# One pass over 122-query tiles for modulation, norms, attention and projection, with two products folded into weights

**Trace summary.** One profiled execution on the slowest core, in us unless ns is written; L12 is line 12 of the kernel. 1 busy time (PEld: TensorE's weight loads), 2 busy tenths in 40 slices (PEclk: granted clock), 3 DMA queues, 4 the chain that ended last, 5 costly groups with the idle time before them and its releaser, 6 DMA issues.

```text
span 2664.3 us, 27020 instructions; the slowest of 8 cores (2641.9 to 2664.3 us)
## 1 busy us (share of the span) xinstructions
PE 2175.0 (82%) x10115; PEld 1005.0 (38%) x10296; DVE 983.8 (37%) x1509; ACT 554.8 (21%) x893; POOL 142.5 (5%) x257
## 2 busy tenths in 40 slices
PE   3431657787756663999999999999999999999998
PEld 0120323333322221444444444444444444444443
DVE  0256233443333676665555400100000000015995
ACT  0011012222220221433333220211202112031231
POOL 5201001101000000000000000000000000000000
PEclk7655787767755776999999999999999999999999
DMA  9512325534422223442331420000000000144771
GB/s 133 76 56 66 41 40 103 94 73 101 96 49 48 87 89 81 132 166 97 125 111 80 158 95 32 5 28 9 24 32 5 28 9 24 41 149 142 247 243 63
DMA packets 98251, 218.26 MB, mean 82 GB/s; under 512 B 23623, under 2 KB 64839, under 8 KB 90062
## 3 DMA queue, kind: packets, MB, share of 16 engines
q0 software_dynamic: 51280, 92.31, 16.8%
q1 hardware_dynamic: 46846, 124.23, 13.5%
HBM read 198.70 MB, written 80.74 MB: 105 GB/s over the span
## 4 chain that ended last, share of the span: by engine, by line
PE 59%; issue 1%; DVE 0%; DMA 0%; DVEq 0%; ACT 0%; POOL 0%; POOLq 0%; ACTq 0%
PE bank L1083 17%; PE bank L1062 17%; PE bank L1119 8%; PE bank L1020 8%; PE bank L1043 8%; PE bank L1032 1%; DMA reg_h<-se_t 0%; PE bank L1100 0%; PE bank L1129 0%; DVE reg_a L1198 0%; DVE nmx L1176 0%; DVE m_run L1183 0%; DVEq L1188 0%; PE bank L1093 0%; DVE reg_s L1208 0%
## 5 line engine op out<-in xcount | busy, mean ns | idle before, releaser
L1340 ACT ACTIVATE reg_h<-bank 128x512 bf16<-128x512 f32 x256 | 152.7, 597 | 706.5 <-PE bank L1062 706.5
L1219 DVE TENSOR_TENSOR reg_e<-bank,gb_rep 128x512 bf16<-128x512 f32 x56 | 36.1, 686 | 690.3 <-PE bank L1083 690.3
L1020 PE MATMUL bank<-xn_fm,reg_h 128*128 128x512 bf16 x1005 | 227.5, 382 | 14.7 <-DVE reg_h L1170 13.7
L1083 PE MATMUL bank<-xn_tm,reg_h 128*128 128x512 bf16 x1002 | 224.9, 379 | 1.1
L1083 PE MATMUL bank<-reg_a,reg_h 128*128 128x512 bf16 x1005 | 224.9, 379 | 1.0
L1043 PE MATMUL bank<-reg_a,xn_tm 128*128 128x512 bf16 x994 | 222.1, 379 | 2.0 <-DVE reg_s L1208 0.5
L1062 PE MATMUL bank<-reg_s,reg_f 128*128 128x512 bf16 x1003 | 221.4, 379 | 1.5 <-DVE reg_s L1208 0.4
L1062 PE MATMUL bank<-reg_s,xn_fm 128*128 128x512 bf16 x1004 | 221.3, 379 | 1.0
L1020 PEld LDWEIGHTS bank<-xn_fm,reg_h 128*128 128x128 bf16 x1024 | 100.4, 98 | 135.5 <-issue 17.2
L1062 PEld LDWEIGHTS bank<-reg_s,xn_fm 128*128 128x128 bf16 x1024 | 99.9, 98 | 121.4 <-issue 0.6
L1083 PEld LDWEIGHTS bank<-xn_tm,reg_h 128*128 128x128 bf16 x1024 | 100.0, 98 | 121.0
(11 more groups left out here) (192 smaller groups left out, 2383.0 us busy)
## 6 DMA issues: line engine op xcount, KB each, us to landing
L_sp<-reg_h SPq DMA_DIRECT2D x32, 1024.0 KB, 3.9
xn_tm<-L_sp SPq DMA_DIRECT2D x20, 1024.0 KB, 13.3
se_st<-slot_embeds POOLq DMA_DIRECT2D x32, 512.0 KB, 4.9
w_bf<-w POOLq DMA_DIRECT2D x32, 512.0 KB, 7.0
wsl<-wmod POOLq DMA_DIRECT2D x96, 128.0 KB, 6.6
xst<-x SPq DMA_DIRECT2D x16, 512.0 KB, 3.5
xrs<-x SPq DMA_DIRECT2D x16, 512.0 KB, 4.4
x_sp<-x2b POOLq DMA_DIRECT2D x16, 512.0 KB, 5.1
```

The lines of the kernel that those rows point to most:

```text
L1020: mm = e.matmul(bank[nb][:, 0:512], se_g[(i // 4) % 2][:, c:c + 128], xn_fm[:, j * N + nb * 512:j * N + (nb + 1) * 512], start=(j == 0), s ...
L1083: mm = e.matmul(bank[4 + 2 * (t % 2) + half][:, 0:512], reg_h[:, hc * 512 + st * 128:hc * 512 + (st + 1) * 128], w2_at(hc, half), start=(h ...
L1340: e.activation(reg_h[:, hc * 512:(hc + 1) * 512], bank[u % 4][:, 0:512], AF.Gelu).then_inc(h_act, 1)
```

**Starting point.**

| | us |
|---|---|
| time, median of 3 runs (2664.82 to 2669.24) | 2666.41 |
| time of the profiled execution | 2665.81 |
| its span on the slowest core, core 0 | 2664.3 |
| spans of the eight cores | 2641.9 to 2664.3 |
| TensorE matmul busy | 2175.0 (82%) |
| VectorE busy | 983.8 (37%) |
| ScalarE busy | 554.8 (21%) |
| GpSimd busy | 142.5 (5%) |

**Reference program.**

```python
mod = (silu(c) @ wmod).reshape(8, 6, 1, 1024)
sa, ca, ga, sb, cb, gb = (mod[:, i] for i in range(6))
ga = (2 * (ga >= 0) - 1) * maximum(abs(ga), 0.25)      # gb likewise
h = layernorm(x) * (1 + ca) + sa
q, k, v = split_heads(h @ w_qkv)                       # 8 heads of 128
q_phi = elu(q @ proj) + 1                              # 64 features; k_phi likewise
s = q_phi . k_phi, for the 7 keys at positions n-3 .. n+3
out = (s @ v) / (s.sum(-1) + 1e-8)
x = x + ga * (out @ w_out + b_out)
h = layernorm(x) * (1 + cb) + sb
xn, se = rms_norm(h, gamma_x), rms_norm(slot_embeds, gamma_slot)   # 4096 slots, 8 experts
logits = xn @ se.T
slots = softmax(logits, over tokens).T @ xn
processed = gelu(slots @ w1) @ w2                      # hidden 4096
x = x + gb * (softmax(logits, over slots) @ processed)
```

**Change tried.** The four blocks of the front part become one block, "front". The features are computed from `wqk`, the product of the q and k weights with `proj`, with the layernorm's factor (1 + ca) folded in, so q and k themselves are never formed; each of the 4 blocks of 512 tokens takes 8 units of 8 matmuls. Likewise (1 + ca) goes into the weight of v and ga into w_out, and the shift sa becomes a bias row. Only sa and ca of the modulation are computed first; ga, cb and sb come later in the same block, and gb in moe. v is computed for 17 windows of 128 keys. A loop of 21 steps then takes 17 tiles of at most 122 queries, whose keys all lie in one such window, and at each step does part of the features, the scores of one tile, its denominators by a matmul with ones, its weighted sum in feature layout, the projection of an earlier 128-token tile, and the second norms and transposes of a still earlier one. Square roots and reciprocals are exp(log) on ScalarE, and min/add/scale passes over tiles go to GpSimd. Most of the slot embeddings' squares and all casts of w1 and w2 move into the logits loop of moe. The host lays out the weights in the order in which they are read. The diff below is cut to the loops and the functions that carry them; the old blocks, which it removes, are left out.

```diff
...
+def nq(i):
+    return QT if i < NA - 1 else N - QT * (NA - 1)
+
...
+def ks(i):
+    return 0 if i == 0 else (N - 128 if i == NA - 1 else QT * i - 3)
+
...
+            def _(e):
+                e.dma_start(proj_bf[:], dr["proj"][:]).then_inc(proj_in, 16)
+                for h in range(2):
+                    e.dma_start(ca_w[:, h * 4096:(h + 1) * 4096], dr["wmod"][1, h]
+                                ).then_inc(ca_in[h], 16)
+                for h in range(2):
+                    e.dma_start(sa_w[h][:, 0:4096], dr["wmod"][0, h]).then_inc(sa_in[h], 16)
+                for p in range(4):
+                    e.dma_start(wvo[:, p * 2048:(p + 1) * 2048],
+                                dr["wv"][:, p * 2048:(p + 1) * 2048]).then_inc(wv_in[p], 16)
+                for p in range(4):
+                    e.dma_start(wkT[:, p * 2048:(p + 1) * 2048],
+                                dr["wkT"][:, p * 2048:(p + 1) * 2048]).then_inc(wk_in, 16)
+                e.wait_ge(col_mm, 1)
...
+                def phi_min(u):
+                    e.wait_ge(e_ok, u + 1)
+                    e.tensor_scalar(e_t[u % 2], e_t[u % 2], 1.0, 0.0, ALU.min, ALU.max
+                                    ).then_inc(em_ok, 1)
+
+                def add_gab(t):
+                    if t == 0:
+                        e.wait_ge(gab_ok, 1)
+                    e.wait_ge(xr_in[t % 4], 16 * (t // 4 + 5))
+                    e.tensor_tensor(xr[t % 4][:], xr[t % 4][:], gab[:], ALU.add
+                                    ).then_inc(xg_ok, 1)
+
...
+                def to_xn(t):
+                    e.wait_ge(xs_ok, t + 1)
+                    e.tensor_scalar(v_at(t, 0, D), h_t[t % 2], xs[:, t:t + 1], 1.0,
+                                    ALU.mult, ALU.mult).then_inc(xn_ok, 1)
+
...
+                def fold(u):
+                    grp, j = u // 8, u % 8
+                    src = wqT if grp else wkT
+                    if j == 0:
+                        e.wait_ge(wq_in if grp else wk_in, 64)
+                    if u >= 2:
+                        e.wait_ge(u_ev, u - 1)
+                    for h in range(H):
+                        c = j * D + h * 128
+                        mm = e.matmul(fb[6 + u % 2][:, h * 64:(h + 1) * 64], src[:, c:c + 128],
+                                      proj_bf[:], start=True, stop=True)
+                    mm.then_inc(f_mm, 1)
...
+                def row_mod(key, w, ready, count):
+                    no = G_NO[key]
+                    e.wait_ge(ready, count)
+                    e.wait_ge(g_ev, no - 2)
+                    for kk in range(DJ):
+                        mm = e.matmul(fb[no % 3][:, 0:512], silu_rep[:, kk * 128:(kk + 1) * 128],
+                                      w[:, kk * 512:(kk + 1) * 512],
+                                      start=(kk == 0), stop=(kk == DJ - 1))
+                    mm.then_inc(g_mm, 1)
...
+                for i in range(NA):
+                    values(i)
+                    if i + 2 < NT:
+                        turn_n(i + 2)
+                    if i == 5:
+                        e.wait_ge(bv_ok, 2)
+                    if 7 <= i < 15:
+                        bias(2 * (i - 7))
+                        bias(2 * (i - 7) + 1)
+                    if 6 <= i < 14:
+                        fold(2 * (i - 6))
+                        fold(2 * (i - 6) + 1)
+                e.wait_ge(v_ev, 2 * NA)
+                e.wait_ge(wqk_ok, 8)
+                for u in range(8):
+                    if u == 4:
+                        e.wait_ge(wqk_ok, 16)
+                    qk(0, u)
+                for h in range(2):
+                    row_mod(("ga", h), ga_w[h], ga_in[h], 16)
+                e.wait_ge(k_in, 112)
+                for s in range(NS):
+                    if s < 12:
+                        qk(s // 4 + 1, 2 * (s % 4))
+                        qk(s // 4 + 1, 2 * (s % 4) + 1)
+                    if s < 4:
+                        row_mod(("cs", s), cs_w, cs_in, 16 * (s + 1))
+                    if s < NA:
+                        scores(s)
+                    if 1 <= s <= NA:
+                        denom(s - 1, 0)
+                        weighted(s - 1)
+                    if 3 <= s < 3 + NT:
+                        project(s - 3, 0)
+                    if 1 <= s <= NA:
+                        denom(s - 1, 1)
+                    if 3 <= s < 3 + NT:
+                        project(s - 3, 1)
+                    if s >= 5:
+                        turn_xn(s - 5)
...
+                def phi(b, u):
+                    no = G_NO[("qk", b, u)]
+                    e.wait_ge(em_ok, 8 * b + u + 1)
+                    if u < 4:
+                        dst = kphi[:, u * N + b * 512:u * N + (b + 1) * 512]
+                    else:
+                        c = (u - 4) * 1024 + (b % 2) * 512
+                        dst = qphi[:, c:c + 512]
+                    e.scalar_tensor_tensor(dst, fb[no % 3][:, 0:512], b1_col[:, u:u + 1],
+                                           e_t[(8 * b + u) % 2], ALU.add, ALU.max
+                                           ).then_inc(g_ev, 1)
...
+                def mask_s(i):
+                    e.wait_ge(sc_mm, i + 1)
+                    w = nq(i)
+                    mk = mask[:, kind(i) * QT:kind(i) * QT + w].unsqueeze(1).broadcast_to(
+                        [128, 4, w])
+                    for par in range(2):
+                        tt = e.tensor_tensor(
+                            s_sb[i % 2][:, par * 4 * w:(par + 1) * 4 * w]
+                            .rearrange("p (f n) -> p f n", n=w),
+                            fb[4 + par][:, 0:4 * w].rearrange("p (f n) -> p f n", n=w),
+                            mk, ALU.mult)
+                    tt.then_inc(sc_ev, 1)
...
+                def project_evict(t, half):
+                    no = G_NO[("p", t, half)]
+                    e.wait_ge(g_mm, no + 1)
+                    if half == 0:
+                        e.wait_ge(xg_ok, t + 1)
+                    xh = xr[t % 4][:, half * 512:(half + 1) * 512]
+                    e.scalar_tensor_tensor(xh, fb[no % 3][:, 0:512], 1.0, xh, ALU.mult, ALU.add,
+                                           accum_out=psum2[:, 2 * t + half:2 * t + half + 1]
+                                           ).then_inc(g_ev, 1)
...
+                for s in range(NS):
+                    t1, t2 = s - 4, s - 5
+                    if 0 <= t1 < NT:
+                        e.wait_ge(g_ev, G_NO[("p", t1, 1)] + 1)
+                        e.tensor_scalar(m2[:, t1:t1 + 1], psum2[:, 2 * t1:2 * t1 + 1],
+                                        psum2[:, 2 * t1 + 1:2 * t1 + 2], 1.0 / D,
+                                        ALU.add, ALU.mult).then_inc(m2_ok, 1)
+                    if t2 >= 0:
+                        e.wait_ge(sqh_ok, t2 + 1)
+                        e.tensor_scalar(qh[:, t2:t2 + 1], qh[:, t2:t2 + 1], QTINY, None, ALU.max
+                                        ).then_inc(mx_ok, 1)
+                    if 0 <= t1 < NT:
+                        e.wait_ge(m2_ok, t1 + 1)
+                        e.scalar_tensor_tensor(a_t, xr[t1 % 4][:], m2[:, t1:t1 + 1], cbr[:],
+                                               ALU.subtract, ALU.mult).then_inc(a_ok, 1)
+                        e.wait_ge(sqx_ok, t1 + 1)
+                        e.scalar_tensor_tensor(nv[:, t1:t1 + 1], m2[:, t1:t1 + 1],
+                                               m2[:, t1:t1 + 1], qx[:, t1:t1 + 1],
+                                               ALU.mult, ALU.subtract).then_inc(nv_ok, 1)
+                    if s < 12:
+                        phi(s // 4 + 1, 2 * (s % 4))
+                    if 0 <= t1 < NT:
+                        e.wait_ge(r2_ok, t1 + 1)
+                        e.wait_ge(a_ok, t1 + 1)
+                        if t1 >= 2:
+                            e.wait_ge(xn_ok, t1 - 1)
+                        e.scalar_tensor_tensor(h_t[t1 % 2], a_t, r2[:, t1:t1 + 1], sbr[:],
+                                               ALU.mult, ALU.add).then_inc(h_ok, 1)
+                    if s < 12:
+                        phi(s // 4 + 1, 2 * (s % 4) + 1)
+                    if s < NA:
+                        mask_s(s)
+                    if s < 4:
+                        cs_evict(s)
+                    if s in (1, 2):
+                        fold_out(2 * s - 2)
+                        fold_out(2 * s - 1)
+                    if 3 <= s < 3 + NT:
+                        project_evict(s - 3, 0)
+                    if 1 <= s <= NA:
+                        out_evict(s - 1)
+                    if 3 <= s < 3 + NT:
+                        project_evict(s - 3, 1)
...
+                def phi_exp(b, u):
+                    no = G_NO[("qk", b, u)]
+                    n = 8 * b + u
+                    if n >= 2:
+                        e.wait_ge(g_ev, G_NO[("qk", (n - 2) // 8, (n - 2) % 8)] + 1)
+                    e.wait_ge(g_mm, no + 1)
```

(189 more changed lines are left out.)

1274 lines of the change are left out of this document (564 added, 710 removed).

**Forecast.** The prediction took waits between engines and blocks to bound the front part. Its new pieces summed to 470 us for 1066, 596 less; with 6 us paid in moe, 2666 - 590 gave about 2076 us, range 2010 to 2180.

**Outcome.** Run time went down by 25.6%.

The kernel after takes 1984.07 us, the median of 10 runs, against 2668.26 us for the kernel before on the same chips. The ratio is 0.7436, with a 95% interval of 0.7427 to 0.7444: 684 us less. The forecast was 2076 us with a range from 2010 us, so the kernel came out faster than the range allowed. In some executions of either kernel one die ran at a lower granted clock and the time was longer, up to 2312.68 us for the kernel after; the ratios, and the times given for the experiments, leave those out. Each experiment is compared in two ways: its time with 1984 us, and its ratio to the kernel before on the same chip with 0.7436. The chips differ by some microseconds (the kernel before took 2668 to 2677 us), so the two ways do too.

What follows compares the result with a forecast made beforehand.

Steps and rivals of the forecast that it cites:

- what bounds the front part: Front part, 1066 us before: no engine is full, so waits between engines and between blocks bind it; the change removes them.
- all but the front part stays: From the logits on: 1598 us with TensorE at full rate, which the change hardly touches.
- the 256 matmuls: Front part: matmuls of the q and k work, removed by the change along with the waits.
- the price of the values: Values in the front part: 17 windows of 16 matmuls, 7 us each, 120 us in all.
- the loop: The 21 steps in the front part: 12 us for 12 full steps, 9 for the 9 others, 225 us.
- The start: Beginning of the front part: 4 modulation slabs and v's weight, 53 us, and some 20 us of start, about 75.
- the first features with the gate: Front part between values and loop: first features and gate ga, 35 us.
- folds and tail: Front part, added to the loop's time: 15 us for folds and tail.
- what the rest pays: Moe, after the front part: 16 matmuls for gb and some waits, 6 us more.

**Why the prediction was wrong in size and right in direction.**

**The main cause.** The kernel fell by 684 us because its front part, up to the first logits, now keeps TensorE supplied. Before, its norms, heads and projection were separate blocks in which TensorE waited again and again for VectorE and ScalarE: it was idle for 470 us of 1066, at a mean granted clock of 0.67. Now it is idle for 114 us of 365, at 0.95. A run shows what the overlap is worth in the loop that takes the tiles through attention, projection and second norms. With the work unchanged, but TensorE made to wait for each result in its 21 steps, the new kernel took 2253 us instead of 1984, 263 to 269 us more. TensorE was idle for 152 us more there and its matmuls were busy for 106 us more, eight of 512 columns for 3.57 us instead of 1.89. That clock effect follows the overlap and is no separate gain in this loop. So by a run some 265 of the 684 us hang on the overlap; the rest is read from the traces.

**A second cause, read from the traces alone: less work.** TensorE's busy time in the front part fell by 345 us, from 596 to 251, and the clock is only a part of that. The attention's small matmuls went from 768, busy for 184 us, to 314, busy for 31. VectorE went from 1023 instructions and 461 us to 403 and 214. No run put this work back, so how the gain divides between less work and more overlap stays open.

**What is not the main cause.** The folded product of the q and k weights with proj saves 256 matmuls. With them issued again the new kernel took 2026 us, 37 to 42 more. That did not put back the casts of q and k and their products with proj, before which TensorE had waited 47 us. Nor did a pass of VectorE or ScalarE get cheaper (1285 ns beside 1225 for 1024 columns, 1057 beside 1056 for a square).

**What else was only read from the traces.** In the old kernel TensorE waited 94 us for VectorE in the first norms, 61 us in the second ones, and 65 us for the weights of the modulation. In the new one the norms run beside the values and in the loop, and TensorE's waits for the modulation's weights are 51 us (23.6 + 18.6 + 5.5 + 3.0 by its list of waits). How much of the 684 us the slow clock would account for by itself stays open too: fillers strewn into the old kernel's heads left their clock at 0.72 and made the kernel 1.2% slower.

**Right: what bounds the front part, and that all but the front part stays.** The forecast said that waits between engines and between blocks bound it, and that the other 1598 us would hardly change. They became 1617.5. The only work it named as saved were the 256 matmuls; that VectorE's and the attention's work falls by much more was left out.

**Wrong: the price of the values.** This is the step that failed most. The forecast took 7 us for each of 17 windows of 16 matmuls, 120 us, from prices of 0.22 us for a matmul at full rate and 0.52 us for one in the old projection. The stretch took 73 us, 4.3 us a window, at a granted clock of 1.00 and with TensorE busy for 72.2 us. The 0.52 us were misread: that is how long one matmul lasted, and the next one starts before it ends. By busy time over count the old projection paid 86.9 / 248 = 0.35 us for one, so that the upper bound was 5.6 us a window, 95 us in all, and at least 25 of the 47 us of this miss come from the reading. The rest comes from taking the price of the old projection, where the granted clock was 0.65 and TensorE waited, for a stage in which it does not wait: here a matmul added 62.9 / 272 = 0.23 us, while one lasted 386 ns.

**Wrong: the loop.** The forecast was 12 us for each of 12 full steps and 9 for each of 9 others, 225 us. TensorE's first step starts at 157.5 us and its last ends at 362.7, 205 us. The first four, which also wait for weights of the modulation, took 13.9 us on the mean, more than forecast. The eight other full ones took 9.6, with one gap on TensorE of 1 us in most, and the nine last 8.1, of which the last two waited 6 us each for GpSimd to scale a tile. What failed is the overlap: the forecast added the hand-overs between the engines to VectorE's time and came to 12 us, while in a full step of 9.73 us TensorE is busy for 8.8, VectorE for 8.0 and ScalarE for 7.4, and most hand-overs are hidden. Even a wait for all results at the head of each step cost 19 to 24 us in all.

**Wrong, smaller.** The start took 66.6 us and not 75, and the first features with the gate 17 and not 35, with TensorE busy throughout. The 15 us for folds and tail became 2, as TensorE's folds of the q and k weights ran among the values. So the front part was 365 us, not 470: 8 + 47 + 17 + 20 + 13 = 105 us less.

**Mis-sized: what the rest pays.** The forecast was 6 us; it was 19.5. TensorE is idle for 9.3 us of the first 55 us of logits, where before it was idle for 1.3 of 44; the 16 matmuls of gb take 3.6 us; the combination takes 237.4 us and not 233.3. These make up 15.7 us, and the rest wasn't traced. The longest idle piece, 6.6 us, stands by the chain of waits behind the gate gb, which comes ahead of the slot norms in VectorE's order; no run moved it. It stayed when the first casts of w1 were moved out of the way, and that kernel gained 3 to 7 us. 105 - 13.5 gives the 92 us by which the forecast was too high.

**Two rates beside it.** The eight matmuls of 512 columns took 3.57 us where TensorE waited after each group and 1.89 us where it did not, which are the two levels of its clock, 1.2 and 2.4 GHz. The Trainium skill, page "TensorE: Matmul & The Clock Gate", section "What's actually happening", has these two clock states, of which the slow one is the default and activity releases it. The trace agrees as to the levels, and as to the values, where TensorE had no gaps and the granted clock was 1.00. For GpSimd, 1024 columns took 2780 ns with two tiles in, against 1225 on VectorE before, and 1118 ns with one, against 753 for the same scaling on VectorE before. The Trainium skill, page "GPSIMD Engine Reference", section "4.1 Engine selection", has it about twice as slow for elementwise operations with two inputs and roughly at line rate for those with one. The trace agrees for two inputs, 2.3 times; for one input it was 1.5 times as slow here.

**What to carry to other kernels.**

Price a matmul of a stream by busy time over count, not by how long one lasts: here one lasted 386 ns and added 0.23 us. Then ask whether the new order leaves gaps: a low granted clock in an old profile may be part of what the change removes. Count the passes and the small matmuls that a new layout drops; here VectorE's busy time fell from 461 to 214 us and that of the attention's small matmuls from 184 to 31. Put the stages of several tiles into one loop, so that each engine's work on one tile stands beside TensorE's on another. In a chain of waits, ask of a long piece whose idle time it is; the 16.9 us wait for slot embeddings was ScalarE's, and taking it away gave 3 to 7 us.

**What the runs showed of the hardware.**

One wait at the head of each step and a wait after every group of matmuls are far apart in clock as well as in time: granted 0.89 and 0.57 in the loop, against 0.93 without either. And filling gaps in the old kernel's heads with 112 small matmuls a head, to a busy share of 77% instead of 68%, moved the granted clock only from 0.70 to 0.72.
